# Image token products made with the text gather, in tiles of 128 rows, and fetched back by the fusion stage

## The chip, the cores and the metric

The kernel is one program on one core of a Trainium2 chip. The metric is the device time of one execution in microseconds (us). TensorE multiplies matrices into the banks of PSUM, VectorE, ScalarE and GpSimd (POOL in the rows) work on tiles, and SyncE (SP) mostly issues DMAs; each engine goes through its own list of instructions in order, and semaphores hold them together.

## The reference

The model fuses images and texts early. All numbers are float32; 64 samples, width D = 192.

```
patches = 16x16 patches of x                      # [64, 196, 768]
tok  = patches @ W.T + b                          # image tokens, [64, 196, 192]
img  = concat(class_token, tok) + pos_emb         # [64, 197, 192]
e    = emb[x_txt]; h = e + (e + P)                # text, [64, 77, 192]
2 x: h = batchnorm(h + attention(h)); h = batchnorm(h + (h @ Wf + bf))
h    = concat(img, h)                             # [64, 274, 192]
h    = h + causal linear attention(layernorm(h))  # 4 heads of 64, gate
h    = h + mixture of experts(layernorm(h))       # 16 experts, at most 64 rows of a sample each
```

The change concerns the product `patches @ W.T`, where it is made and how its result gets to the place where the position embedding is added to it.

## The kernel before

It has three stages, one after the other, and each is a block in which every engine has its own list.

**Text** (`text_phase`). It begins with a gather: GpSimd fetches the embedding rows of the texts by indirect DMAs, four texts at a time (line 213), TensorE turns them (lines 353 and 354) and VectorE adds the position rows (lines 495 and 497). TensorE and VectorE wait for `loaded`, nine small DMAs on SP's queue (lines 188 to 197). Then come two layers of attention, batch norm and a feed-forward product over all texts; their first step on ScalarE is a pass over the whole tile `h` (line 317). In the end the texts lie in the tile `txt`.

**Fusion** (`fusion_phase`). A loop of 68 turns, laid out as straight code on every engine, which works on several samples at once: in turn i the image product and the first norm of sample i, queries, keys, values and gate of sample i - 1 (`queries_keys`, `values_gate`), scores, numerators and output product of sample i - 2 (`attend`, `numerators`), and routing of samples i - 3 and i - 4. The sequence is written out by hand in `turn` of each engine. For sample i these steps matter here:

- SP loads the patches (line 686, 594 KB), in the order of its queue behind the stores of an older sample (`store_rows`), and waits for `tok_done` before it overwrites one of two buffers.
- `tokens` (line 825) makes the products in bank 0: twelve of 99 rows x 192 columns, in two chunks of the sequence. It is called in three parts: part 0 after the turning of `ln` (line 971), part 1 after the turning of `o` (line 984), part 2 at the start of the next turn (line 945).
- VectorE adds the position and bias rows to it (line 1073, into `h`), takes the statistics, GpSimd the power (line 748), VectorE makes `ln` (line 1114), TensorE turns it (line 969), VectorE and ScalarE copy it out as `xT` (lines 1129, 809, 810).
- A turn later follow queries and keys in banks 3 to 6 (line 877), whose first instruction waits for `h2_ready` (line 872), since the third piece of the output product lies in bank 3. ScalarE reads them (lines 792, 793), VectorE makes the feature maps (line 1052, `fm`).
- Two turns later: scores, masked by VectorE (line 1027, `masks`), numerators (line 919), `o` (line 1124), its turning (line 979), copies `oT` (lines 1132, 813), the output product (line 991, banks 6 and 3), and the gate and sum on VectorE (lines 1154 to 1159), which release `h2_ready`.
- Three turns later: statistics (lines 1033 to 1041), GpSimd's power (line 736), `ln2` (line 1047), and the routed row `rt` (line 1063), which releases `normed`. TensorE turns `rt` (line 953) between the scores of one sample and the values of another. GpSimd makes `ob` (lines 767, 770) when the router's result is there (line 1150).

**Experts** (`moe_phase`). 153 tiles of 128 routed rows; the down product (line 1359, `m_y`) has 128 x 128 weights and 192 columns.

Of the kernel before, what the change touches and what calls it, by code (L numbers as in the profile page):

```python
# [30 lines left out]
FCOL = 4 * TXT  # L31
FSTEPS = BATCH // 4
# [64 lines left out]
def text_phase(nc, io, txt, ident, sems):  # L97

    with ExitStack() as ctx:
# [37 lines left out]

        ps_s = S.ps("scores", [128, 4, 512])
# [22 lines left out]
        dve_chain, passed_dve, passed_pool = S.sem("dve_chain"), S.sem("passed_dve"), S.sem("passed_pool")  # L161

# [101 lines left out]
        def _(act):  # L264
            act.wait_ge(loaded, 16 * LOADS)
            act.wait_ge(cleared, 4)

# [66 lines left out]
            with act.Fori(0, FSTEPS // 2) as j:  # L334
                for par in range(2):
# [5 lines left out]
                                   scale=aff2[0:D1, 0, 1:2], bias=aff2[0:D1, 1, 1:2]).then_inc(y_ready, 1)  # L341

        @block.tensor
        def _(pe):
# [3 lines left out]
            with pe.Fori(0, BATCH // (2 * GATHERS)) as j:  # L348
                for par in range(2):
                    pe.wait_ge(gathered[par], GATHERS * (16 * j + 16))  # L350
                    for g in range(GATHERS):
                        pe.wait_ge(embedded, 2 * GATHERS * j + par * GATHERS + g + 1)
                        pe.transpose(ps_s[:, g % 2, 0:TXT], rows[:, par, g, 0:D0], ident[0:TXT, 0:TXT])
                        pe.transpose(ps_s[0:D1, g % 2, TXT:2 * TXT], rows[:, par, g, D0:D], ident[0:TXT, 0:TXT]).then_inc(rows_turned, 1)
# [226 lines left out]
def fusion_phase(nc, io, out, txt, ident, rows_dram, table_dram, run, sems):  # L581

    with ExitStack() as ctx:
        S = Scope(nc, ctx, "f")
        S.sem = lambda name: sems.sem(f"f_{name}")
        xk = S.sb("patches", [128, 2, KP, 2 * CH])
        wt = S.sb("w_tok", [128, KP, D])
# [55 lines left out]
        xk_in = [S.sem("xk_in0"), S.sem("xk_in1")]  # L644
        rows_out = [S.sem("rows_out0"), S.sem("rows_out1")]
        slots_out = [S.sem("slots_out0"), S.sem("slots_out1")]
        (tok_done, h_ready, text_ready, var1, rstd1, ln1, xT_turned, xT_lo, xT_hi, qk_done, qk_read, fm,
# [3 lines left out]
             "tok_done", "h_ready", "text_ready", "var1", "rstd1", "ln1", "xT_turned", "xT_lo", "xT_hi", "qk_done",  # L651
# [4 lines left out]
        LOADS = 12  # L656
# [12 lines left out]
        def _(sp):  # L669
# [35 lines left out]
            with sp.Fori(0, (BATCH - LAG - 1) // 2) as j:  # L705
                for k in range(2):
                    store_rows(2 * j + 1 + k, (1 + k) % 2)
                    load_patches(2 * j + LAG + 1 + k, k)
# [856 lines left out]
```

## Time and profile before

| | before |
|---|---|
| runs (3), median and range | 3202.3 us (3199.87 to 3203.62) |
| profiled execution | 3205.91 us, span 3204.1 us |
| mean granted TensorE clock | 0.968 |
| busy, of the span | TensorE 89%, VectorE 61%, GpSimd 43%, ScalarE 28% |
| image products (line 832) | 1,536 instructions |
| text gather | about 2 to 110 us |
| text layers | about 110 to 802 us |
| fusion | about 802 to 2456 us |
| experts | about 2466 to 3204 us |

The shares are means over stages with different limits, so they say little of one stage. In the rows below a line of the timeline begins with the start of an instruction and its time in us; `x24` at its end means that 24 instructions in a row are merged in it, and brackets give how long the engine was idle before it and what ended that.
### The profile page before, as it was taken

What the parts mean: (1) busy time and instruction counts of PE and PEld (TensorE: products, weight loads), DVE (VectorE), ACT (ScalarE), POOL (GpSimd) and SP (SyncE); (2) the same over time, 40 slices, a digit from 0 to 9 for tenths busy, and PEclk for the clock granted to TensorE, in tenths of its full rate; (3) what the DMA queues carried; (4) which work ended last, traced back from release to release, by engine and by line L of the source; (5) the groups of instructions that cost most, each with busy time, mean ns of one, the idle gap of its engine ahead of it and who ended that gap; (6) DMA issues with size and microseconds to landing.
All of it is one profiled execution on the core that took longest, in us unless ns stands there. A gap on an engine that the chain in (4) does not pass through costs nothing. (4 is left out here: it accounts for less than half of the span.)

```text
span 3204.1 us, 83029 instructions
## 1 busy us (share of the span) xinstructions
PE 2854.1 (89%) x30110; PEld 2422.3 (76%) x30111; DVE 1964.9 (61%) x5792; ACT 891.4 (28%) x2390; POOL 1381.3 (43%) x1948
## 2 busy tenths in 40 slices
PE   2688788879699999999999999999993799999998
PEld 1477557754588888888788878888773799999998
DVE  2587668765377777777777777777775233333332
ACT  0356445643122222222222222222220111111111
POOL 6344314330245454445445454445454344444443
PEclk9999999986899999999999999999995899999999
DMA  1000000000211112111211111111212656556653
GB/s 41 15 0 0 1 1 0 0 1 0 72 48 48 48 53 58 48 48 48 63 48 48 48 55 56 48 48 50 61 33 108 209 197 190 191 197 196 191 193 111
DMA packets 122579, 229.99 MB, mean 72 GB/s; under 512 B 44943, under 2 KB 84139, under 8 KB 122120
## 3 DMA queue, kind: packets, MB, share of 16 engines
q1 hardware_dynamic: 73992, 92.42, 9.7%
q10 hardware_dynamic: 22032, 90.25, 8.9%
q0 software_dynamic: 26352, 44.60, 4.1%
q8 instruction: 129, 2.11, 0.3%
q14 instruction: 74, 0.61, 0.1%
HBM read 175.86 MB, written 56.06 MB: 72 GB/s over the span
## 5 line engine op out<-in xcount | busy, mean ns | idle before, releaser
L1359 PE MATMUL m_y<-m_wo,m_hidT 128*128 x1836 | 323.9, 326 | 0.7 <-DVE m_ob L1436 0.7
L832 PE MATMUL f_bank<-f_w_tok,f_patches 128*99 128x192 f32 x1536 | 289.8, 333 | 20.5 <-DMA f_patches<-in_patches 20.5
L1260 POOL DMA_INDIRECT out<-m_ob,m_ids x153 | 158.9, 1038 | 340.7 <-DVE m_ob L1436 335.7
L1359 PEld LDWEIGHTS m_y<-m_wo,m_hidT 128*128 128x128 f32 x1836 | 294.8, 190 | 1.1 <-issue 1.0
L919 PEld LDWEIGHTS f_bank<-f_va,f_at 128*77 128x77 f32 (+2 forms) x3072 | 247.9, 160 | 46.9 <-issue 46.8
L919 PE MATMUL f_bank<-f_va,f_at 128*77 128x65 f32 (+2 forms) x3072 | 255.0, 244 | 21.9 <-ACT f_va L800 21.9
L832 PEld LDWEIGHTS f_bank<-f_w_tok,f_patches 128*99 128x99 f32 x1536 | 239.5, 168 | 21.4 <-issue 20.6
L1424 DVE TENSOR_SCALAR m_hidT<-m_u 128x384 f32<-128x384 f32 x153 | 85.3, 558 | 276.3 <-PE m_u L1348 276.3
L767 POOL TENSOR_SCALAR f_ob<-f_rt 99x192 f32<-99x192 f32 x192 | 147.1, 775 | 244.7 <-DVE f_rt L1150 244.7
L758 POOL DMA_INDIRECT expert_table<-f_tid_i,f_slot x192 | 193.3, 1007 | 111.9 <-DVE f_slot L1108 67.6
L748 POOL TENSOR_TENSOR f_rs<-f_ve,f_minus_half 99x3 f32<-99x3 f32 x64 | 55.2, 862 | 426.3 <-DVE f_ve L1086 426.3
L1342 PE MATMUL m_u<-m_xa,m_wi 128*128 128x128 f32 x1836 | 231.0, 276 | 1.6 <-ACT m_xa L1298 1.6
L1342 PEld LDWEIGHTS m_u<-m_xa,m_wi 128*128 128x128 f32 x1836 | 225.9, 193 | 2.2 <-issue 2.2
L792 ACT ACTIVATE f_e<-f_bank 128x274 f32<-128x274 f32 x256 | 103.1, 403 | 391.1 <-PE f_bank L881 391.1
L1294 ACT ACTIVATE m_hidT<-m_u 128x384 f32<-128x384 f32 x153 | 75.2, 492 | 472.2 <-PE m_u L1348 472.2
L890 PE MATMUL f_bank<-f_wv,f_xT 128*99 128x256 f32 (+1 forms) x768 | 192.9, 386 | 0.0
L1252 POOL DMA_INDIRECT m_rows<-token_rows,m_ids x153 | 155.4, 1016 | 77.1 <-issue 50.4
L1436 DVE SCALAR_TENSOR_TENSOR m_ob<-m_y,m_rows 128x192 f32<-128x192 f32 x153 | 63.9, 418 | 197.1 <-PE m_y L1359 197.1
L1027 DVE TENSOR_TENSOR f_at<-f_bank,f_mask 99x274 f32<-99x274 f32 (+1 forms) x512 | 184.4, 424 | 0.0
L517 DVE RECIPROCAL t_inv<-t_k_bank 128x77 f32<-128x77 f32 (+1 forms) x128 | 112.5, 879 | 87.7 <-PE t_k_bank L399 87.3
L508 DVE TENSOR_REDUCE t_top<-t_scores 77x12 f32<-77x924 f32 x128 | 138.9, 1085 | 27.8 <-PE t_scores L380 27.8
L890 PE MATMUL f_bank<-f_wg,f_xT 128*99 128x192 f32 (+1 forms) x768 | 146.6, 331 | 0.0
(230 smaller groups left out, 6734.7 us busy)
## 6 DMA issues: line engine op xcount, KB each, us to landing
m_wi<-in_wi ACTq DMA_DIRECT2D x153, 576.0 KB
f_patches<-in_patches SPq DMA_DIRECT2D x64, 594.0 KB, 4.4
token_rows<-f_rt SPq DMA_DIRECT2D x64, 150.0 KB
token_rows<-f_rt SPq DMA_DIRECT2D x64, 148.5 KB
m_wo<-in_wo SPq DMA_DIRECT2D x1, 9216.0 KB, 25.4
token_rows<-f_rt SPq DMA_DIRECT2D x64, 116.7 KB
out<-f_ob SPq DMA_DIRECT2D x64, 74.2 KB
out<-f_ob SPq DMA_DIRECT2D x64, 73.5 KB
```

What stands on the lines that cost most here:

```text
L508: dve.tensor_reduce(out=top[:, par, :, :], in_=s, axis=AX.X, op=ALU.max).then_inc(topped, 1)
L517: dve.reciprocal(inv[:, par:1 + 2 * par, :], d_ps[:, par:1 + 2 * par, :]).then_inc(inverted, 1)
L758: pool.indirect_dma_start(out=table_dram, out_offset=bass.IndirectOffsetOnAxis(ap=slot[rows, p2, n:n + 1], axis=0), in_=tid_i[rows, p2, n: ...
L767: mm = pool.tensor_scalar(ob[:, q, n, :], rt[:, q, n, 0:D], rt[:, q, n, 2 * D:2 * D + 1], None, ALU.mult)
L832: mm = pe.matmul(B[0][0:CH, n * D:(n + 1) * D], xk[:, p2, k, n * CH:(n + 1) * CH], wt[:, k, :], start=(k == 0), stop=(k == KP - 1))
L890: return pe.matmul(B[3 + bank][0:CH, col:col + width], xT[rows, p2, level, C_OFF[cc]:C_OFF[cc] + CH], w[rows, level, :], start=start, stop ...
L919: mm = pe.matmul(B[3 + n][0:C_LEN[n], hh * (AD + 1):(hh + 1) * (AD + 1)], at[:, hh, at0:at0 + C_LEN[n]], va[:, p2, jj, hh, :], start=(jj = ...
L1027: dve.tensor_tensor(at[0:CH, hh, lo:hi], B[3 + n % 4][0:CH, 0:hi - lo], mask[:, lo:hi], ALU.mult).then_inc(masked, 1)
L1252: pool.indirect_dma_start(out=g[:, p, :], out_offset=None, in_=rows_dram, in_offset=bass.IndirectOffsetOnAxis(ap=idt[:, p:p + 1], axis=0), ...
L1260: pool.indirect_dma_start(out=out.rearrange("b t n -> (b t) n"), out_offset=bass.IndirectOffsetOnAxis(ap=idt[:, p:p + 1], axis=0), in_=ob[ ...
L1342: pe.matmul(ps_u[f // HC][:, c * TILE:(c + 1) * TILE], wi[:, w, f * 128:(f + 1) * 128], xa[:], start=(c == 0), stop=False, skip_group_chec ...
L1359: mm = pe.matmul(ps_y[:, 0:D], hidT[:, par, f, :], wo[:, ds(e, 1), f, :].rearrange("p e n -> p (e n)"), start=(f == 0), stop=(f == FC - 1))
```

## The change

- In the text stage SP loads the token weights and, for each of 49 pairs of 128-row tiles (256 of the 12,544 patch rows), the patches, into a ring of three. TensorE makes the products of a pair in the former q or k bank, ScalarE copies them out and stores them to a DRAM tensor, `image_rows`. The text rows are turned between the pairs, two texts after each of the first 32.
- The host lays the patches out for it: 49 blocks of 128 partitions x 6 KB, with no empty columns.
- In the fusion stage `tokens` and its three calls are gone, and so are the loads of patches and token weights. SP loads a sample's rows from DRAM into two halves of a tile, two DMAs a sample; a memset of that tile is added. The addition into `h` reads this tile.
- The output product lies in banks 0 and 6 instead of 6 and 3. Queries and keys wait for `vg_ready` at their start and for `h2_ready` only ahead of the last bank.

```diff
@@ text_phase, SP @@
+            def load_patches(u):
+                if u >= IRING:
+                    sp.wait_ge(image_made, u - IRING + 1)
+                sp.dma_start(xk[:, u % IRING, :, :, :].rearrange("p a k t -> p (a k t)"),
+                             io["patches"][u, :, :]).then_inc(patches_in[u % IRING], 16)
+
             sp.dma_start(ids[:], io["ids"]).then_inc(loaded, 16)
+            sp.dma_start(wt[:], io["w_tok"]).then_inc(wt_in, 16)
+            load_patches(0)
...
+            for u in range(1, IPAIRS):
+                load_patches(u)
@@ text_phase, ScalarE @@
+            for u in range(IPAIRS):
+                act.wait_ge(image_made, u + 1)
+                if u >= 2:
+                    act.wait_ge(image_out[u % 2], 16 * (u // 2))
+                act.activation(image[:, u % 2, :, :], (ps_q, ps_k)[u % 2][:, 0:2 * D].rearrange("p (a n) -> p a n", a=2),
+                               ACT.Copy).then_inc(image_copied, 1)
+                act.wait_ge(image_copied, u + 1)
+                act.dma_start(image_dram[u * PAIR:(u + 1) * PAIR, :].rearrange("(a p) n -> p a n", p=128),
+                              image[:, u % 2, :, :]).then_inc(image_out[u % 2], 16)
@@ text_phase, TensorE @@
+            def image_rows(u):
+
+                pe.wait_ge(patches_in[u % IRING], 16 * (u // IRING + 1))
+                if u >= 2:
+                    pe.wait_ge(image_copied, u - 1)
+                for a in range(2):
+                    for k in range(KP):
+                        mm = pe.matmul((ps_q, ps_k)[u % 2][:, a * D:(a + 1) * D], xk[:, u % IRING, a, k, :], wt[:, k, :],
+                                       start=(k == 0), stop=(k == KP - 1))
+                mm.then_inc(image_made, 1)
+
+            for u in range(IPAIRS):
+                image_rows(u)
+                for b in range(2 * u, min(2 * u + 2, BATCH)):
+                    turn_rows(b)
@@ fusion_phase, SP @@
-            def load_patches(b, p2):
-                sp.wait_ge(tok_done, b + 1)
-                carry(sp, passed_sp)
-                sp.dma_start(xk[:, p2, :, :].rearrange("p k t -> p (k t)"),
-                             io["patches"][ds(b, 1), :, :].rearrange("b p n -> (b p) n")).then_inc(xk_in[p2], 16)
+            def load_image(b, p2):
+
+                if not isinstance(b, int) or b >= 2:
+                    sp.wait_ge(h_ready, b)
+                    carry(sp, passed_sp)
+                for n in range(2):
+                    sp.dma_start(image[1 - n:1 - n + IMG // 2, p2, n, :], image_v[ds(b, 1), n, :, :].rearrange("b t n -> (b t) n")).then_inc(image_in[p2], 16)
@@ fusion_phase, TensorE @@
-                if finished:
-                    pe.wait_ge(h2_ready, m - 1)
-                elif attended:
+                if attended:
                     pe.wait_ge(vg_ready, 4 * m)
                 for w, first in ((wq, 0), (wk, 2)):
                     for c in range(2):
+                        if first + c == 3 and finished:
+                            pe.wait_ge(h2_ready, m - 1)
...
-                if a:
-                    tokens(i, p2, 2)
...
-                if following:
-                    tokens(i + 1, q2, 0)
...
-                if following:
-                    tokens(i + 1, q2, 1)
...
-                        bank, col = (B[6], n * D) if n < 2 else (B[3], 0)
+                        bank, col = (B[0], n * D) if n < 2 else (B[6], 0)
@@ fusion_phase, VectorE @@
-                    dve.wait_ge(tok_done, i + 3)
-                    dve.tensor_tensor(h[:, p4, 0:2, :], B[0][0:CH, 0:2 * D].rearrange("p (c n) -> p c n", c=2), posb[:],
-                                      ALU.add).then_inc(h_ready, 1)
+                    dve.wait_ge(image_in[p2], 32 * (i // 2 + 1))
+                    dve.tensor_tensor(h[:, p4, 0:2, :], image[:, p2, :, :], posb[:], ALU.add).then_inc(h_ready, 1)
```

## Rows read from the trace of the kernel before

**Rows 1.** Windows: busy us (and instructions) per engine; clock, DMA share, GB/s

```profile
0.00:110.00 110.00, 26.43 (x128) 15.49 (x129) 30.16 (x141) 0.02 (x1) 66.45 (x87) 1.00 0.18 40
1000.00:2300.00 1300.00, 1242.51 (x9776) 1051.99 (x9776) 979.52 (x3560) 335.04 (x998) 637.53 (x733) 1.00 0.18 52
2498.00:3204.00 706.00, 695.16 (x5814) 656.97 (x5814) 221.69 (x612) 117.50 (x306) 312.18 (x304) 0.99 0.57 183
```

**Rows 2.** Timeline of the gather: start, us, engine, line, operation, idle before

```profile
9.67 0.19 DVE L481 TENSOR_SCALAR t_ids_low<-t_ids 77x64 f32<-77x64 int32 x1 [0.20 <-DMA t_hv<-in_ones]
...
19.03 0.39 PE L353 MATMUL t_scores<-g_ident,t_rows 77*128 77x77 f32 x1 [19.03 <-DMA t_rows<-in_emb,t_ids_now]
...
109.50 0.34 PE L354 MATMUL t_scores<-g_ident,t_rows 77*64 77x77 f32 x1
...
110.53 1.28 ACT L317 ACT_TABLE_LOAD   x1 [110.40 <-DVEq L500]
```

**Rows 3.** Timeline of one expert tile, TensorE: down product and what follows

```profile
2801.78 2.12 PE L1359 MATMUL m_y<-m_wo,m_hidT 128*128 x12
2803.74 1.50 PE L1342 MATMUL m_u<-m_xa,m_wi 128*128 128x128 f32 x12
```

**Rows 4.** Timeline of a full fusion turn, TensorE

```profile
1495.56 1.09 PE L877 MATMUL f_bank<-f_xT,f_wq 128*128 128x274 f32 x4
...
1518.38 2.17 PE L832 MATMUL f_bank<-f_w_tok,f_patches 128*99 128x192 f32 x12
1520.39 1.09 PE L877 MATMUL f_bank<-f_xT,f_wq 128*128 128x274 f32 x4
```

**Rows 5.** Timeline of the same turn, VectorE

```profile
1498.56 0.79 DVE L1052 SCALAR_TENSOR_TENSOR f_qk<-f_e,f_r 128x274 f32<-128x274 f32 x2
1499.85 1.03 DVE L1052 SCALAR_TENSOR_TENSOR f_qk<-f_e,f_r 128x274 f32<-128x274 f32 x2 [0.49 <-ACT f_r L793]
...
1502.15 1.07 DVE L1063 SCALAR_TENSOR_TENSOR f_rt<-f_ln,f_rms,f_lnw 99x192 f32<-99x192 f32 x3
...
1515.23 0.44 DVE L1132 COPY f_oT<-f_bank 128x274 f32<-128x274 f32 x1 [1.21 <-PE f_bank L979]
```

**Rows 6.** Timeline of turns 63 and 64: TensorE, then VectorE, then GpSimd

```profile
2383.43 0.68 PE L979 MATMUL f_bank<-g_ident,f_o 99*128 99x99 f32 x6 [0.98 <-ACT f_xT L810]
2384.73 2.17 PE L991 MATMUL f_bank<-f_wo,f_oT 128*99 128x192 f32 x12 [0.63 <-DVE f_oT L1132]
...
2388.75 1.16 PE L877 MATMUL f_bank<-f_xT,f_wq 128*128 128x274 f32 x4 [1.47 <-DVE f_h L1159]
...
2371.07 1.07 DVE L1063 SCALAR_TENSOR_TENSOR f_rt<-f_ln,f_rms,f_lnw 99x192 f32<-99x192 f32 x3
...
2384.14 0.44 DVE L1132 COPY f_oT<-f_bank 128x274 f32<-128x274 f32 x1 [1.21 <-PE f_bank L979]
...
2390.01 0.65 DVE L1041 TENSOR_SCALAR f_ve<-f_mv 99x3 f32<-99x3 f32 x1
...
2392.54 1.61 DVE L1052 SCALAR_TENSOR_TENSOR f_qk<-f_e,f_r 128x274 f32<-128x274 f32 x4
...
2395.41 1.07 DVE L1063 SCALAR_TENSOR_TENSOR f_rt<-f_ln,f_rms,f_lnw 99x192 f32<-99x192 f32 x3
...
2389.24 1.40 POOL L770 TENSOR_TENSOR f_ob<-f_ob,f_rt 99x576 f32<-99x576 f32 x1
```

**Rows 7.** Head of the fusion stage: timeline, then the window 822 to 826

```profile
821.79 6.30 PE L832 MATMUL f_bank<-f_w_tok,f_patches 128*99 128x192 f32 x24 [20.48 <-DMA f_patches<-in_patches]
828.20 0.56 DVE L1073 TENSOR_TENSOR f_h<-f_bank,f_pos_bias 99x384 f32<-99x384 f32 x1 [11.84 <-PE f_bank L832]
...
822.00:826.00 4.00, 4.00 (x13) 3.64 (x14) 0.00 (x0) 0.00 (x0) 0.00 (x0) 0.50 0.03 9
```

**Rows 8.** Windows of text fetches and a bulk load; page's DMA issues, us to landing

```profile
30.00:100.00 70.00, 19.80 (x96) 11.61 (x96) 17.83 (x96) 0.00 (x0) 49.08 (x60) 1.00 0.19 40
2471.00:2476.00 5.00, 0.00 (x0) 0.00 (x0) 4.93 (x3) 0.00 (x0) 0.00 (x0) 0.50 0.95 413
...
f_patches<-in_patches SPq DMA_DIRECT2D x64, 594.0 KB, 4.4
```

More of the change, by code:

```diff
@@ L136, in text_phase @@
         tb = S.sb("tb", [128, 2, 2, FCOL])
+        wt = S.sb("w_tok", [128, KP, D])
+        xk = S.sb("patches", [128, IRING, 2, KP, 128])
+        image = S.sb("image", [128, 2, 2, D])
         ps_s = S.ps("scores", [128, 4, 512])
@@ L347, in _, with turn_rows @@
             pe.sem_inc(rows_turned, 2 * GATHERS)
[L348 to L354, printed above, removed]
+            pe.wait_ge(wt_in, 16)
+            def turn_rows(b):
+                par, g = (b // GATHERS) % 2, b % GATHERS
+                if g == 0:
+                    pe.wait_ge(gathered[par], 16 * GATHERS * (b // (2 * GATHERS) + 1))
+                pe.wait_ge(embedded, b + 1)
+                pe.transpose(ps_s[:, g % 2, 0:TXT], rows[:, par, g, 0:D0], ident[0:TXT, 0:TXT])
+                pe.transpose(ps_s[0:D1, g % 2, TXT:2 * TXT], rows[:, par, g, D0:D], ident[0:TXT, 0:TXT]).then_inc(rows_turned, 1)
+            def image_rows(u):
[11 more added lines that the diff above has]
+                    turn_rows(b)
             def project(pair, par):
@@ L578, in carry, with fusion_phase @@
     engine.sem_inc(sem, 1)
-def fusion_phase(nc, io, out, txt, ident, rows_dram, table_dram, run, sems):
+def fusion_phase(nc, io, out, txt, ident, image_dram, rows_dram, table_dram, run, sems):
     with ExitStack() as ctx:
@@ L586, in fusion_phase @@
         S.sem = lambda name: sems.sem(f"f_{name}")
-        xk = S.sb("patches", [128, 2, KP, 2 * CH])
-        wt = S.sb("w_tok", [128, KP, D])
+        image = S.sb("image", [CH, 2, 2, D])
         posb = S.sb("pos_bias", [CH, 2, D])
@@ L716, in _ @@
             pool.memset(pad_ids[:], NO_ROW).then_inc(made, 1)
+            for t in (image,):
+                pool.memset(t[:], 0.0).then_inc(made, 1)
             for t in (h, th, den):
@@ L822, in _ @@
             pe.wait_ge(made, MADE)
-            pe.sem_inc(tok_done, 2)
-            def tokens(i, p2, part):
-                if part == 0:
-                    pe.wait_ge(h_ready, i + 1)
-                    pe.wait_ge(xk_in[p2], 16 * ((i - p2) // 2) + 16 if isinstance(i, int) else 8 * (i - p2) + 16)
-                n, runs = ((0, range(0, KP // 2)), (0, range(KP // 2, KP)), (1, range(KP)))[part]
-                for k in runs:
-                    mm = pe.matmul(B[0][0:CH, n * D:(n + 1) * D], xk[:, p2, k, n * CH:(n + 1) * CH], wt[:, k, :],
-                                   start=(k == 0), stop=(k == KP - 1))
-                if part == 2:
-                    mm.then_inc(tok_done, 1)
             def turned(source):
@@ L939, in turn @@
                 q2 = 1 - p2
-                following = not isinstance(i, int) or i + 1 < BATCH
-                if isinstance(i, int) and i == 0:
-                    tokens(0, 0, 0)
-                    tokens(0, 0, 1)
-                if a:
-                    tokens(i, p2, 2)
                 if b1:
```

41 lines of the change are left out of this document (25 added, 16 removed).

## The prediction

> **What bounds the kernel now.** I read the windows by stage first, then the timeline of one fusion turn, then the drain of the fusion loop. In the gather stage TensorE works 26 of 110 us; in the fusion stage it is busy 1242.5 of 1300 us (96%), VectorE 75%; in the last stage TensorE is full [rows 1]. So the change carries work from a stage where TensorE waits into one of the stages where it seems to be the bound. What has to be found out is what the gather stage costs once it holds the products, and whether a fusion turn gets shorter by what TensorE sheds. In the gather stage the indirect fetches of GpSimd set the pace: the first rows are turned at 19.03, the last end at 109.50 + 0.34 = 109.84 [rows 2]. A steady fusion turn lasts 1520.39 - 1495.56 = 24.83 us, and its 24 image products (12 of the program, each issued as two) stand in three places (part 0, 1 and 2 of `tokens`): six instructions after the turning of `ln`, six after the turning of `o`, and twelve at the end, which fill the time from 1518.38 to 1520.39 [rows 4].
>
> **What the gather stage costs afterwards.** 12,544 rows in 128-row tiles are 49 pairs of tiles, each 12 products, so 24 instructions, 1,176 instead of 1,536. An instruction of this very shape (128x128 weights, 192 columns) is in the last stage: twelve `m_y` from 2801.78 to 2803.74, 0.163 us each at a granted clock of 0.99 to 1.00, the 2.4 GHz level [rows 1, 3]. A pair is 24 x 0.163 = 3.92 us. Where the granted clock reads 0.50 (1.2 GHz), 13 of the old products took 4.00 us, 0.31 each [rows 7]; I use that for the first pair only, since afterwards TensorE has no long gap.
> Start: TensorE waits for all nine small loads, which VectorE saw complete at 9.67 [rows 2]; 576 KB of weights and 768 KB of patches now stand ahead of them on SP's queue, so I take 10.5 (bounds 9.7 and 13). The first pair, cold at the start, ends about 17; the first text rows, at 19.03 so far, come about 1 us later behind those loads, at 20. From there 48 pairs take 48 x 3.92 = 188.2 and the 128 text transposes some 0.08 each (an estimate: 77 of 192 columns of 0.163 are 0.065, and a little for the change of operands), together 10. Another 2 us for the clock after the gap. The end: 20 + 188 + 10 + 2 = 220, which is 110 us after 109.84. The text gathers (64 texts turned between 19.03 and 109.84) now run behind two pairs for every four and are hidden.
> What follows must go through ScalarE in order: one more copy and one DMA issue (I allow 0.6 us for both) stand ahead of its `h` pass, but its table load of 1.28 us, the only one of the program, moves into the stage [rows 2]; I count -0.7. The other copies of ScalarE lie in time in which it did nothing (idle until 110.40 [rows 2]); without that cover each would add the same.
> DMA of a pair: 768 KB in, 192 KB out, 116 KB of text rows. A bulk load showed 413 GB/s at a share of 0.95, so 435 at full share; the text gathers 40 GB/s at 0.19, 211 at full share, and I give the 768-byte stores that rate too [rows 8]. That is 786/435 + 315/211 = 3.3 us of the 4.2 us of a pair. A load may take two pair times, 8 us, with the ring of three; the 594 KB load so far landed in 4.4 [rows 8], 5.7 when scaled. So it is hidden, at 0.78 of the queues. Bounds of this stage: +104 (0.160 us an instruction, earliest start, no clock loss) to +125 (0.3 us more a pair for shared queues).
>
> **What a fusion turn gives back.** Taken as TensorE time, the 24 instructions are 24 x 0.1635 = 3.9 us of 24.83. But each of the three groups stands in front of a wait, and the drain of this very kernel shows what stands behind them. In its turn 63 there is no following image, so the first two groups are absent, and the third is absent ahead of turn 64. TensorE then waits there 0.98 us for `xT` from ScalarE, 0.63 for `oT` from VectorE and 1.47 for `h2` [rows 6]. A turn without products can be measured from `normed` (end of line 1063) to the next: 2371.07 + 1.07 = 2372.14 to 2395.41 + 1.07 = 2396.48, 24.34 us, against 24.83 in a full turn. **The products are worth 0.49 us a turn, not 3.9.**
> Where it goes: from `normed` to the `oT` copy (line 1132) it is 1515.23 - 1503.22 = 12.01 us with products and 2384.14 - 2372.14 = 12.00 without [rows 5, 6]. This half is TensorE's own dense work on three other images, ended by the wait for `xT`, and the first group lies wholly in that wait. From the `oT` copy to the next `normed` it is 12.82 against 12.34. This half belongs to VectorE: output product, gate, norm statistics, GpSimd's power, `ln2`, four feature maps, four masks, line 1063. Of the gain, 0.2 is the second group, and 0.71 is the feature maps' wait for ScalarE (0.49 idle and a pair of 1.03 instead of 0.80; in turn 64 four took 1.61 without a stop); 0.4 to 0.5 is lost again, because the earlier statistics meet GpSimd's `ob` addition: line 1041 took 0.65 and ended with line 770 at 2390.64 [rows 5, 6].
> The other edits of the turn: the output products' move to banks 0 and 6 lets the queries start about 1.5 us before `h2` is there, yet in turn 64, where they did wait, the feature maps already ran without a stop, so it adds nothing; if that is wrong it is worth at most those 1.5. The `h` addition keeps its 384 columns and now waits for two row loads of 73.5 KB. They are asked for in the order of SP's queue behind the stores of an older image, which already stood before the patch load; they have over a turn, 24 us, where 594 KB needed 4.4 [rows 8]. I cost them at nothing. If they were late, that addition, the statistics and the turning of `ln` would all be late with them.
> Full turns: from `normed` of turn 3 to that of turn 63 are 60 intervals, 60 x 0.49 = 29 us; the last ones are like this already. Bounds of a turn: 0.2 (only the second group) and 0.95 (the 0.71 comes through too).
> Head of the stage: so far the first 24 products run from 821.79 on for 6.30 us and the `h` addition starts at 828.20 [rows 7]. The rows should land near 819 (bounds 817.5 and 822, after one more memset of about 0.7), 9 us earlier. The 24 of the end of turn 0, between 3.9 and 6.3 us at the two clocks, taken as 5.6, and 3.9 in turn 1 go too, less about 1 us of wait each, so 4.6 and 2.9; TensorE, no longer warmed by them, gives back some 2.5 at the lower clock [rows 7]. I take 14 (bounds 9 and 17).
>
> **Sum.** +110 - 0.7 - 29 - 14 = +66 us. The profiled execution took 3205.9 us (span 3204.1); that is 3.6 above the median of the runs, 3202.3. Set against the median: 3268 us.
>
> **The rivals.**
> *Every fusion turn gets shorter by its TensorE work.* Then 24.83 - 3.92 = 20.9 us, 60 x 3.92 = 235 back, +110 - 0.7 - 235 - 14 = -140, 3062 us: faster. For it: TensorE at 96%. Against it: turn 63, measured. It decides from (110 - 15)/60 = 1.6 us saved a turn. The Trainium skill, "Perfetto Trace Analysis", section "Identifying the Most-Contended Engine", says to take the engine of the highest occupancy first; by that rule this rival would be the forecast, and the trace speaks against it here. 4%.
> *No collision with GpSimd.* If `ob` clears before the statistics in steady turns, a turn saves 0.92 and the sum is +40: 3242 us. Against it: lines 767 and 770 wait for line 1150, which follows line 1132 on VectorE and so hangs on the same `oT` as the gate, and the order of turn 64 should come back in each turn. 12%.
> *The patch loads set the pace of the gather stage.* With 5.7 us a pair, one load at a time, the stage ends 49 x 1.45 = 71 us later: 3339 us. It decides as soon as a pair's transfers take over 4.2 us, so if bulk loads with stores and gathers beside them run under some 290 GB/s. For it: 1.1 MB a pair, about 260 GB/s, is more than the 183 of the last stage [rows 1]. Against it: a share of 0.78. 10%.
> *The change brings the fusion turn nothing* (waits simply take the products' place): 3268 + 29 = 3297. 4%.
>
> **How the numbers follow.** The forecast has 70%. With the unknown costs (gather stage 104 to 125, turn 0.2 to 0.95, head 9 to 17) it goes from 3240 to 3300, which takes in the second and the last rival; the faster rival and the slow loads stay outside. 3242 to 3300. A difference of 0.2%, 6 us, is about what a measurement of this kernel can tell from none. Faster by more: 4% for the first rival and a little for a sum of small errors, 0.05; within: 0.02; slower: 0.93.
>
> **What would show it.** In the gather stage: TensorE at over 90%, pairs 4.2 us apart up to the last text row and 3.9 after it, its end near 220, no long waits on patches. In a fusion turn: a period of 24.3, TensorE waiting about 1 us for `xT`, 0.6 for `oT`, and 1 to 2 us between the scores of the first and the second half for the masks; four feature maps in 1.6 us, and line 1041 near 0.65 beside line 770. A period under 23.2 would undo the forecast, as would pairs over 4.6 us.

## The result and the profile after

| | before | after |
|---|---|---|
| runs, median and range | 3203.0 us (4 runs, 3199.9 to 3204.6) | 3470.7 us (4 runs, 3467.0 to 3475.3) |
| ratio to before, 95% interval | | 1.084 (1.082 to 1.086) |
| profiled execution | 3205.9 us, span 3204.1 | 3467.0 us, span 3465.2 |
| mean granted clock | 0.968 | 0.903 |
| first `normed` (VectorE, line 1096 after) starts at | 881.5 us | 980.8 us |
| `normed` to `normed`, mean of 60 turns | 24.83 (24.82 to 24.84) | 27.49 (25.82 to 28.87) |

The changed kernel is slower, as forecast, but by 268 us and not by 66; the time lies far outside the range. The windows of the kernel after, with the columns of [rows 1], say in which stage:

```profile
0.00:220.00 220.00, 204.76 (x1298) 203.81 (x1300) 33.13 (x143) 24.82 (x50) 66.04 (x87) 0.98 0.81 242
1100.00:2600.00 1500.00, 1277.58 (x8906) 1036.23 (x8904) 1043.16 (x3703) 348.54 (x1039) 699.54 (x766) 0.86 0.10 30
2758.00:3465.00 707.00, 695.97 (x5814) 657.61 (x5814) 221.67 (x612) 117.19 (x306) 311.29 (x305) 0.99 0.56 183
```

The gather stage is full of TensorE work at a clock of 0.98, the experts are as before [rows 1], and in the fusion stage the granted clock, 1.00 before, is 0.86. The timeline of the gather stage after (TensorE, then ScalarE) answers to [rows 2]:

```profile
10.24 5.57 PE L400 MATMUL t_q_bank<-t_w_tok,t_patches 128*128 128x192 f32 x24 [10.24 <-DMA t_hv<-in_ones]
...
28.27 4.11 PE L400 MATMUL t_q_bank<-t_w_tok,t_patches 128*128 128x192 f32 x24
...
32.48 4.11 PE L400 MATMUL t_k_bank<-t_w_tok,t_patches 128*128 128x192 f32 x24
...
217.11 4.06 PE L400 MATMUL t_q_bank<-t_w_tok,t_patches 128*128 128x192 f32 x24
...
227.47 0.40 PE L414 MATMUL t_q_bank<-t_hqk,t_wqk 64*128 64x154 f32 x1 [2.43 <-POOL t_hv L243]
...
15.92 1.28 ACT L294 ACT_TABLE_LOAD   x1 [15.78 <-PE t_q_bank L400]
...
980.78 1.07 DVE L1096 SCALAR_TENSOR_TENSOR f_rt<-f_ln,f_rms,f_lnw 99x192 f32<-99x192 f32 x3
```

The same places in the kernel before, and the longest wait of TensorE in its full turn:

```profile
117.40 0.40 PE L361 MATMUL t_q_bank<-t_hqk,t_wqk 64*128 64x154 f32 x1
...
881.49 1.07 DVE L1063 SCALAR_TENSOR_TENSOR f_rt<-f_ln,f_rms,f_lnw 99x192 f32<-99x192 f32 x3
...
1508.07 3.93 PE L919 MATMUL f_bank<-f_va,f_at 128*99 128x65 f32 x48 [0.35 <-ACT f_va L800]
```

Pairs start 32.48 - 28.27 = 4.21 us apart, the last ends at about 221, and the first query product of the text layers comes at 227.47 where it came at 117.40: 110.1 us. The head of the fusion stage gave back 110.1 - (980.78 - 881.49) = 10.8 us up to the first `normed`. So the terms of the sum for the gather stage, the table load and the head hold within 4 us, and the loss sits in the 60 turns: 60 x (27.49 - 24.83) = +160 instead of -29. TensorE in one of them (line 1014 turns `o`, 1024 is the output product, 920 the queries, 903 the scores, 933 the values), beside [rows 4, 6]:

```profile
1503.08 1.05 PE L903 MATMUL f_bank<-f_qk 64*99 64x274 f32 x4 [1.86 <-DVE f_at L1060]
...
1506.04 2.54 PE L933 MATMUL f_bank<-f_wv,f_xT 128*99 128x256 f32 x6
...
1517.81 0.68 PE L1014 MATMUL f_bank<-g_ident,f_o 99*128 99x99 f32 x6 [0.98 <-ACT f_xT L866]
1519.11 4.13 PE L1024 MATMUL f_bank<-f_wo,f_oT 128*99 128x192 f32 x12 [0.63 <-DVE f_oT L1164]
...
1523.80 1.89 PE L920 MATMUL f_bank<-f_xT,f_wq 128*128 128x274 f32 x4
```

The waits are those of turn 63 of before to the hundredth, 0.98 for `xT` and 0.63 for `oT` [rows 6]. What follows them is not: the twelve instructions of the output product took 2.17 us there and take 4.13 here. The same holds behind the wait for the masks, 1.86 us between the two halves of the scores: the first six value products take 2.54 us (1.48 in the next turn, where that wait is 0.23). The clock (sixth column of numbers behind the length, PE clock) in windows of 3 us:

```profile
1503.00:1506.00 3.00, 2.63 (x18) 2.29 (x19) 3.00 (x11) 0.00 (x0) 0.74 (x1) 0.80 0.00 0
1506.00:1509.00 3.00, 3.00 (x12) 2.27 (x11) 2.75 (x16) 0.68 (x2) 0.51 (x1) 0.63 0.00 0
...
1515.00:1518.00 3.00, 2.02 (x25) 1.87 (x24) 1.20 (x4) 0.78 (x2) 0.41 (x1) 1.00 0.01 0
1518.00:1521.00 3.00, 2.37 (x12) 2.07 (x11) 1.79 (x9) 0.90 (x3) 0.30 (x1) 0.57 0.00 0
1521.00:1524.00 3.00, 3.00 (x18) 2.70 (x17) 0.72 (x2) 0.00 (x0) 2.92 (x4) 0.50 0.00 0
```

Twice in this turn TensorE goes to 1.2 GHz, each time behind waits that the full turn of the kernel before does not have. Theory A is therefore: the longer turn is the clock, and it fell because the waits are empty. Rival B: row fetches, new banks or the later `h2` wait lengthen the turn, and the clock only follows.

### The profile page after: what moved, and what is told of

It reads as the page before. It is cut to its first block and busy times, and to the rows that moved or that the text cites. A ratio compares the mean times of both kernels' runs of the same rounds, so it can differ in the third digit from the quotient of the medians.

```text
span 3465.2 us, 82595 instructions
## 1 busy us (share of the span) xinstructions
PE 2998.6 (87%) x29750; PEld 2527.2 (73%) x29751; DVE 1992.7 (58%) x5792; ACT 914.0 (26%) x2439; POOL 1417.9 (41%) x1949
## 5 line engine op out<-in xcount | busy, mean ns | idle before, releaser
L1024 PE MATMUL f_bank<-f_wo,f_oT 128*99 128x192 f32 x768 | 228.7, 477 | 40.2 <-DVE f_oT L1164 40.2
L933 PE MATMUL f_bank<-f_wv,f_xT 128*99 128x256 f32 (+1 forms) x768 | 262.6, 492 | 0.0
L1024 PEld LDWEIGHTS f_bank<-f_wo,f_oT 128*99 128x99 f32 x768 | 191.0, 259 | 65.0 <-ACT f_oT L869 49.5
L903 PE MATMUL f_bank<-f_qk 64*99 64x274 f32 x512 | 112.8, 434 | 102.5 <-DVE f_at L1060 101.0
L933 PEld LDWEIGHTS f_bank<-f_wv,f_xT 128*99 128x99 f32 (+1 forms) x768 | 155.7, 219 | 52.1 <-issue 17.0
```

What stands on the lines that cost most here:

```text
L933: return pe.matmul(B[3 + bank][0:CH, col:col + width], xT[rows, p2, level, C_OFF[cc]:C_OFF[cc] + CH], w[rows, level, :], start=start, stop ...
L1024: mm = pe.matmul(bank[0:CH, col:col + D], oT[:, k, C_OFF[n]:C_OFF[n] + CH], wo[:, k, :], start=(k == 0), stop=(k == 1))
```

## The experiments

Times are medians; a turn is the mean of the 60 intervals from `normed` to `normed` in the profiled execution, with the shortest and longest; the clock is the mean over a stretch of steady turns, 1,250 to 1,500 us long.

| kernel | us | ratio (95%) | turn, us | clock |
|---|---|---|---|---|
| before | 3203 | 1 | 24.83 (24.82 to 24.84) | 1.00 |
| after | 3470.7 | 1.084 (1.082 to 1.086) | 27.49 (25.8 to 28.9) | 0.86 |
| twelve idle products a turn | 3303.7 | 1.031 (1.029 to 1.032) | 24.82 (24.81 to 24.83) | 1.00 |
| six, in the `xT` and `oT` waits | 3300.5 | 1.029 (1.027 to 1.031) | 25.05 (24.0 to 27.0) | 0.96 |
| six, in the mask wait | 3379.9 | 1.055 (1.053 to 1.057) | 26.01 (24.2 to 26.8) | 0.92 |
| nine, three in each wait | 3256.6 | 1.017 (1.015 to 1.018) | 24.01 (24.0 to 24.3) | 1.00 |
| three, one in each wait | 3356.6 | 1.047 (1.045 to 1.050) | 25.66 (24.2 to 27.0) | 0.93 |
| nine, `h2` wait put back | 3337.8 | 1.042 (1.040 to 1.044) | 25.39 (24.7 to 26.3) | 0.97 |
| before, products thinned | 3222.3 | 1.006 (1.005 to 1.008) | 25.26 (24.3 to 28.3) | 0.97 |
| before, gather work added | 3324.8 | 1.038 (1.036 to 1.039) | 24.82 (24.81 to 24.83) | 1.00 |
| half of the change | 3228.5 | 1.008 (1.006 to 1.009) | 24.63 (24.0 to 27.0) | 0.97 |
| half, and the mask wait filled | 3186.4 | 0.995 (0.993 to 0.997) | 24.00 (23.97 to 24.01) | 1.00 |
| before, third group in the mask wait | 3321.8 | 1.036 (1.034 to 1.038) | 26.76 (25.5 to 27.3) | 0.96 |
| the same, with bank 5 | 3156.6 | 0.985 (0.984 to 0.987) | 24.03 (23.98 to 24.43) | 1.00 |

### Twelve idle products put back

```diff
+            def filler(n, bank=0):
+                for _ in range(n):
+                    pe.matmul(B[bank][0:CH, 0:D], wo[:, 0, 0:CH], wo[:, 1, :], start=True, stop=True, skip_group_check=True)
...
                     turned(ln).then_inc(xT_turned, 1)
+                    filler(3)
...
                     mm.then_inc(oT_turned, 1)
+                    if a:
+                        filler(3)
...
                     counts(i - 3)
+                if a and b2:
+                    filler(6, 3)
```

> The changed kernel with twelve products a turn put back at the three places where the token products stood (three behind the turning of x, three behind the turning of o, six behind the counts), of the same shape, their results read by nobody. Theory A (TensorE, relieved of its products, is found idle in its waits and granted 1.2 GHz for parts of each turn): the granted clock of the fusion stage returns from 0.86 to 0.98 or more, the turn from 27.5 to 24.3-25.3 us, and 60 turns give back 130 to 190 us of the 3467, so 3275 to 3335 us in spite of more work. Rival B (the longer turn comes from the row fetches, the new banks or the later h2 wait): the turn stays at 27 us or grows, 3450 to 3500 us.

3303.7 us, the turn 24.82, in all 60 intervals between 24.81 and 24.83. The window of the stage:

```profile
1100.00:2400.00 1300.00, 1242.53 (x9778) 1052.19 (x9778) 977.59 (x3561) 334.88 (x998) 635.61 (x733) 1.00 0.12 33
```

The clock is back at 1.00, TensorE is as busy as before [rows 1], and work that nobody uses makes the kernel 167 us faster. Rival B falls: row fetches, banks and the late `h2` wait are all in this kernel, and its turn is that of before.

### Only some of the waits filled

The first edit without its last place; six in the mask wait alone (just before the score with n = 4 in `attend`); and three, three and three:

```diff
+                            if n == 4 and projected:
+                                filler(6)
                             if n >= 4:
                                 pe.wait_ge(masked, 8 * m + n - 3)
```

> The changed kernel with only the six products put back that stood behind the two waits in the second half of the turn (three behind the turning of x, three behind the turning of o); the six behind the counts stay out. Their results are read by nobody. Theory A: the output product, 4.13 us at 1.2 GHz in the changed kernel, comes back to 2.1 us. A1, the waits for xT and oT alone make the clock fall: the whole turn is back at 24.3 to 24.8 us, 3270 to 3305 us. A2, the wait for the masks between the halves of the scores makes a fall of its own: the transposes and the values behind it stay slow, the turn is 25 to 26.5 us, 3315 to 3410 us. Rival B (row fetches, banks, h2 wait): 27 us and more, 3450 to 3500 us.

> The changed kernel with six products read by nobody in one place alone: between the two halves of the scores, where TensorE waits 1.6 to 1.9 us for VectorE's masks. Theory A2 (two falls of the clock in a turn, each with its own wait): the transposes and the values behind the scores come back to 2.4 GHz, while the output product behind the waits for xT and oT stays at 4.1 us; the turn is 25.3 to 26.5 us, 3335 to 3410 us. Rival A1 (one fall feeds the other): the whole turn is mended, 24.0 to 24.8 us, 3260 to 3305 us. If the products do nothing but lengthen the wait: 27.5 us and more, 3467 us or above.

> The changed kernel with nine products a turn read by nobody: three behind the turning of x, three behind the turning of o, three between the halves of the scores, so each of the waits in which the clock fell is filled. In the run with the first six alone the turns were 24.0 us wherever the clock held and 25.1 to 27.0 us where it fell in the wait for the masks. Theory A: the clock holds in every turn, each takes 24.0 us, which is 60 x 3.49 = 209 us off the changed kernel, 3258 us (3250 to 3270). Rival: the 24.0 us turns are short for another reason, such as the distance between the queues, and the mixture stays: 3290 to 3320 us.

3300.5, 3379.9 and 3256.6 us. The first time lies in the range of A1, not of A2; it varied from 3291.7 to 3318.2, and the profiled execution is the longest. Its turns are those of A2, a mixture: 27 of 60 take 24.0 us, the others up to 27.0. The second time is A2 too, and the third is theory A to within 2 us. TensorE with the `xT` and `oT` waits filled (values of one turn, output product, then scores of the next), and with the mask wait filled (values, output product):

```profile
1009.48 2.80 PE L933 MATMUL f_bank<-f_wv,f_xT 128*99 128x256 f32 x6
...
1023.97 2.11 PE L1032 MATMUL f_bank<-f_wo,f_oT 128*99 128x192 f32 x12
...
1033.23 1.05 PE L903 MATMUL f_bank<-f_qk 64*99 64x274 f32 x4 [1.24 <-DVE f_at L1068]
```

```profile
1610.45 1.48 PE L940 MATMUL f_bank<-f_wv,f_xT 128*99 128x256 f32 x6
...
1622.47 3.57 PE L1031 MATMUL f_bank<-f_wo,f_oT 128*99 128x192 f32 x12 [0.63 <-DVE f_oT L1171]
```

Each filled wait mends what stands behind it, and the unfilled one keeps its fall: 2.11 us for the output product beside 2.80 for the values, then 1.48 beside 3.57. With all three filled every turn takes 24.0 to 24.3 us. With the mask wait alone filled, the clock did not fall in six of the 60 turns; this is one of them:

```profile
1454.63:1478.86 24.23, 21.67 (x175) 17.91 (x175) 18.85 (x69) 6.37 (x19) 13.39 (x14) 1.00 0.12 34
```

So a turn at 2.4 GHz takes 24.23 us with the `xT` and `oT` waits empty and 24.0 with them filled, and the clock's part of the changed kernel is 60 x (27.49 - 24.23) = 196 to 60 x (27.49 - 24.01) = 209 us. The kernels without products and with nine differ by 214.

### One product in each wait

```diff
-                    filler(3)
+                    filler(1)
...
-                        filler(3)
+                        filler(1)
...
-                                filler(3)
+                                filler(1)
```

> The changed kernel with one product read by nobody in each of the three waits, three in place of nine. How little keeps the clock is open. Theory A: the turn is 24.0 us wherever the granted clock stays at 2.4 GHz and over 25 us where it does not, so the time lies between the 3257 us of nine products and the 3471 us of none, with a clock of the stage between 0.86 and 1.00; I take 3300 to 3400 us. Rival (the time follows the number of products, not the clock): shorter than with nine, below 3250 us.

3356.6 us at a clock of 0.93: shorter than with none, longer than with nine. Nine of the 60 turns took under 24.5 us. The rival falls: by it the time would have been shorter than with nine. All 51 falls of the clock in these turns begin at or right behind the wait for the masks, 1.1 to 1.2 us long here, and none behind the wait of 0.63 us for `xT`.

### The products of the kernel before, thinned

```diff
-                n, runs = ((0, range(0, KP // 2)), (0, range(KP // 2, KP)), (1, range(KP)))[part]
+                n, runs = ((0, range(0, 1)), (0, range(1, 1)), (1, range(1)))[part]
...
-                                   start=(k == 0), stop=(k == KP - 1))
+                                   start=(k == 0), stop=True)
```

> The kernel before, with its banks, its waits and its patch loads, but one of the six k-steps of each token product, so 4 instead of 24 matrix instructions a turn (the other five k-steps of the tokens are left out). No product is made in the gather stage and no row is fetched. Theory A (clock): the turn grows by about as much as in the changed kernel, to 26.5-27.5 us, the clock of the stage falls below 0.9, and with 60 turns at +1.7 to +2.7 us and the head about 14 us shorter the time is 3290 to 3350 us, slower than the kernel that does the work. Rival B (fetches, banks, h2 wait): the turn is 24.3 us as the forecast read off the drain, 3160 us.

3222.3 us, between the two. 45 of the 60 turns took 24.3 us, the others up to 28.3. VectorE and GpSimd, then TensorE in a short turn; last, TensorE in a long one:

```profile
1627.89 0.65 DVE L1041 TENSOR_SCALAR f_ve<-f_mv 99x3 f32<-99x3 f32 x1
...
1624.19 2.84 POOL L767 TENSOR_SCALAR f_ob<-f_rt 99x192 f32<-99x192 f32 x3 [3.79 <-DVE f_rt L1150]
...
1646.95 2.16 PE L991 MATMUL f_bank<-f_wo,f_oT 128*99 128x192 f32 x12 [0.63 <-DVE f_oT L1132]
```

```profile
883.62 3.63 PE L991 MATMUL f_bank<-f_wo,f_oT 128*99 128x192 f32 x12 [0.63 <-DVE f_oT L1132]
```

The short turn is the forecast's in length and in its second half: 24.34 us, 0.63 for `oT`, line 1041 at 0.65 beside GpSimd's `ob`. The long one, 28.0 us, has the same wait for `oT` and the slow output product. So 24.34 was right for a turn at 2.4 GHz, and within one program the turns that fell to 1.2 GHz took 3.7 us more. I had expected nearly every turn to fall, and three of four did not. The number of products does not explain that: one product in each wait is six instructions a turn, against four here, and held the clock in nine turns only. But there every fall came at the mask wait, which the short turns here do not have; here the falls came at the waits for `xT` and `oT` and at that for `h2`, 15 each.

### The gather work alone

The gather stage of the changed kernel, with the patches in a second layout of its own, and the fusion stage of the kernel before, whole; against the kernel before:

```diff
-            text_phase(nc, io, txt, ident, S)
+            text_phase(nc, io, txt, ident, image_dram, S)
             fusion_phase(nc, io, out, txt, ident, rows_dram, table_dram, run, S)
```

> The fusion stage of the kernel before, whole, behind the gather stage of the changed kernel: every token product is made twice, the rows of the gather stage are stored and read by nobody. The first term of the forecast by itself: +110 us from the gather stage and nothing from the turns, which stay at 24.8 us, so 3313 us (3307 to 3320). If the gather work cost the fusion stage something as well (a colder start, another layout of memory), it would be over 3325 us.

3324.8 us, about 120 more than before and 5 over the range. The first `normed` starts at 991.44, 110.0 us later, and the turns are 24.82: up to there it is the term of the forecast. The rest shows in the expert stage, in one stretch of 100 us where TensorE (busy, clock, DMA share, GB/s) is not full, and in the timeline of it:

```profile
2755.00:2855.00 100.00, 96.56 (x790) 0.97 0.57 181
```

```profile
2780.65 2.90 PE L1395 MATMUL m_u<-m_xa,m_wi 128*128 128x128 f32 x12 [3.44 <-issue]
```

TensorE stood still for 3.44 us with nothing in the profile that it waited for. What that was stays open; it lies outside the fusion turns.

### The `h2` wait put back

Nine idle products, and the wait for `h2` in front of the first query product, as in the kernel before:

```diff
-                if attended:
+                if finished:
+                    pe.wait_ge(h2_ready, m - 1)
+                elif attended:
                     pe.wait_ge(vg_ready, 4 * m)
...
-                        if first + c == 3 and finished:
-                            pe.wait_ge(h2_ready, m - 1)
```

> The changed kernel with the nine products a turn read by nobody that held the clock (24.0 us a turn, 3257 us), and with the wait for h2 put back in front of the first query product, so the new banks of the output product bring nothing to the queries. Forecast's reading (the queries' earlier start adds nothing): 24.0 us, 3250 to 3265 us. Rival (the new banks are what makes 24.0 of the 24.34 us that turns without products took with the old banks): 24.34 us, 60 x 0.34 = 20 us more, 3270 to 3285 us.

3337.8 us, worse than both readings. Turns of 24.7 and 26.3 us take turns; queries and keys (line 927) of a 26.3 and of a 24.7:

```profile
1605.75 1.16 PE L927 MATMUL f_bank<-f_xT,f_wq 128*128 128x274 f32 x4 [1.54 <-DVE f_h L1201]
...
1607.87 2.19 PE L927 MATMUL f_bank<-f_xT,f_wk 128*128 128x274 f32 x4
...
1632.05 1.16 PE L927 MATMUL f_bank<-f_xT,f_wq 128*128 128x274 f32 x4 [1.54 <-DVE f_h L1201]
...
1633.80 1.19 PE L927 MATMUL f_bank<-f_xT,f_wk 128*128 128x274 f32 x4
```

With the clock held the wait costs 24.70 - 24.00 = 0.70 us a turn, and of two equal waits of 1.54 us one is followed by a fall (keys 2.19 us) and one is not. So in a kernel whose other waits are filled, starting the queries before `h2` is worth something.

### Half of the change

The second piece of each image (rows 99 to 196) is made in the gather stage, 25 pairs in place of 49; the six products of the first piece stay in the `xT` and `oT` waits. The second kernel adds four small idle products in the mask wait.

```diff
-IPAIRS = BATCH * IMG // PAIR
+IPAIRS = -(-BATCH * (IMG // 2) // PAIR)
...
-                for b in range(2 * u, min(2 * u + 2, BATCH)):
+                for b in range(u * BATCH // IPAIRS, (u + 1) * BATCH // IPAIRS):
...
+                for k in (range(0, KP // 2), range(KP // 2, KP))[part]:
+                    mm = pe.matmul(B[0][0:CH, 0:D], xk[:, p2, k, :], wt[:, k, :], start=(k == 0), stop=(k == KP - 1))
...
-                    dve.tensor_tensor(h[:, p4, 0:2, :], image[:, p2, :, :], posb[:], ALU.add).then_inc(h_ready, 1)
+                    dve.tensor_tensor(h[:, p4, 1, :], image[:, p2, :], posb[:, 1, :], ALU.add)
+                    dve.tensor_tensor(h[:, p4, 0, :], B[0][0:CH, 0:D], posb[:, 0, :], ALU.add).then_inc(h_ready, 1)
```

> Half of the change, with the whole computation: the rows 99 to 196 of each sequence (the second piece of the image tokens) are made in the gather stage, in 25 pairs of 128-row tiles in place of 49; the products of the first piece (six a turn) stay in the fusion stage behind the turning of x and of o, where they fill the two waits. Gather stage: 25 pairs at 3.9 us and the 64 text rows at 0.155 us end at about 118 us, so 0 to 8 us later than before. Head of the fusion stage: half of the cold products gone, -7 us. Theory A2 (the mask wait still drops the clock in some turns, as in the run with six products in the two waits, whose turns averaged 25.1 us): 60 x +0.2, so 3200 to 3225 us. Rival (the clock holds, turns of 24.0 us): -50 us, 3150 to 3165 us.

> The kernel with half of the change and four small products read by nobody (128x99 by 128 columns) between the halves of the scores. Theory A: every wait in which the clock fell is filled, the turn is 24.0 us throughout, -50 us from 60 turns, -7 us from the head, +0 to +8 us from the gather stage: 3145 to 3165 us, faster than the kernel before. Rival (products in the mask wait do not hold the clock, or the token products with their loads need 24.8 us a turn whatever the clock does): 3195 to 3225 us.

3228.5 and 3186.4 us, the first just above its range, the second between its two. The turns came as theory A has them, a mixture without the mask wait filled and 24.00 us with it. The gather stage did not: in the second kernel the first query product of the text layers came at 153.66, 36 us later than before, and the first `normed` at 909.45, 28 us later and not about as early. Its text rows (TensorE), and the start of two fetch groups (GpSimd):

```profile
95.29 4.11 PE L400 MATMUL t_k_bank<-t_w_tok,t_patches 128*128 128x192 f32 x24
...
126.31 0.37 PE L390 MATMUL t_scores<-g_ident,t_rows 77*128 77x77 f32 x1 [2.20 <-DMA t_rows<-in_emb,t_ids_now]
...
84.36 0.18 POOL L231 COPY t_ids_now<-t_ids_ok 77x4 int32 x1 [4.91 <-PE t_scores L391]
```

TensorE waits for rows, and GpSimd, 4.91 us, for TensorE to turn the rows of the buffer that it wants to fill. I had added up the TensorE work only; with pairs of 4.1 us between the texts and two buffers of four texts, these waits let the fetches and the products hold each other up.

### All products in the fusion stage, the third group in the mask wait

The kernel before without any gather work; six products move from the end of the turn into the mask wait. In the second kernel the third piece of the output product also moves from bank 3 to bank 5, so that only the keys wait for `h2`.

```diff
-                if a:
+                if a and not b2:
                     tokens(i, p2, 2)
...
+                            if n == 4 and between:
+                                between()
                             if n >= 4:
...
-                    attend(i - 2, p2, projected=b1)
+                    attend(i - 2, p2, projected=b1, between=(lambda: tokens(i, p2, 2)) if a else None)
...
+                        if first + c == 2 and finished:
+                            pe.wait_ge(h2_ready, m - 1)
...
-                        bank, col = (B[6], n * D) if n < 2 else (B[3], 0)
+                        bank, col = (B[6], n * D) if n < 2 else (B[5], 0)
```

> The kernel before with all its token products in the fusion stage and no work in the gather stage; only the third group, six products, moves from the end of the turn, where the queries wait behind it, into the wait between the halves of the scores. Theory A (what a turn costs is the chain of VectorE and the clock, not TensorE's sum): the products fill a wait of 1.6 us that is there anyway and hold the clock; the turn is 24.34 us as in the thinned kernel's undisturbed turns, 60 x 0.49 = 29 us less, 3175 us (3150 to 3185). Rival (TensorE is full: a product costs its 0.33 us wherever it stands): the turn stays at 24.8 us or grows by the length that does not fit into the wait, 3200 to 3230 us.

> The same kernel as the one with the third group between the halves of the scores, with the third piece of the output product in bank 5 and not in bank 3, so that the two query products start without h2 and only the key products wait for it. Theory A: 24.0 us a turn as in the changed kernel with its waits filled, 60 x 0.83 = 50 us less than before, 3153 us (3145 to 3165). Rival (the banks bring nothing): the same as with bank 3, 3175 us.

3321.8 and 3156.6 us: a miss, and theory A. TensorE with bank 3, then with bank 5 (lines 879 queries and keys, 832 token products; the window is two turns with bank 3):

```profile
1598.22 1.16 PE L879 MATMUL f_bank<-f_xT,f_wq 128*128 128x274 f32 x4 [1.55 <-DVE f_h L1161]
...
1600.06 2.19 PE L879 MATMUL f_bank<-f_xT,f_wk 128*128 128x274 f32 x4
...
1625.48 1.16 PE L879 MATMUL f_bank<-f_xT,f_wq 128*128 128x274 f32 x4 [1.54 <-DVE f_h L1161]
...
1627.24 1.19 PE L879 MATMUL f_bank<-f_xT,f_wk 128*128 128x274 f32 x4
...
1607.54:1658.90 51.36, 46.96 (x377) 39.48 (x376) 37.66 (x137) 12.75 (x38) 24.33 (x28) 1.00 0.17 50
```

```profile
1614.95 1.17 PE L879 MATMUL f_bank<-f_xT,f_wq 128*128 128x274 f32 x4
...
1616.72 1.19 PE L879 MATMUL f_bank<-f_xT,f_wk 128*128 128x274 f32 x4
...
1620.55 2.19 PE L832 MATMUL f_bank<-f_w_tok,f_patches 128*99 128x192 f32 x12
```

Taken from the end of the turn, the products uncover the `h2` wait, and the miss has two parts. In 19 of the 60 turns the clock did not fall; two of them fill the window above, 51.36 us, so 25.68 each, 1.34 more than forecast and 0.85 more than before, at 2.4 GHz throughout: the `h2` wait and the products in the mask wait now stand one behind the other. In the other 41 turns the clock fell behind the `h2` wait and a turn took up to 27.28 us, which makes 1.08 more in the mean. So theory A's price of this turn was wrong even without the clock, and the rival, by which the turn grows by what does not fit into the wait, was right in part. With the banks changed nothing waits there, the products fill the mask wait, and the turn is 24.03 us with all twelve products in it. This kernel beats both: some 47 us faster than before, 314 faster than after.

## Why the prediction went wrong, step by step

- **Gather stage, +110: right.** 110.1 us, pairs 4.21 us apart, no long waits for patches at a DMA share of 0.81 and 242 GB/s; the rival of the patch loads did not come. (The 290 GB/s under which it was to come do not follow from 1.1 MB in 4.2 us; that is 260.) The table load moved as said.
- **Head, -14: nearly.** 10.8 us to the first `normed` by the query product's delay (within the bounds of 9 and 17).
- **Fusion turns, -29: wrong; this is the step that failed.** "The products are worth 0.49 us a turn, not 3.9" was read off one turn of the drain and multiplied by 60. As the cost of their work it was sound: the thinned kernel repeats that turn, 24.34 us, 45 times, and with the new banks it is 24.23. The waits came as forecast, too: 0.98 for `xT`, 0.63 for `oT`, 1.86 for the masks. But the turn was measured while the clock stood at 2.4 GHz, and the forecast took for granted that it stays there in a row of such turns; it allowed for the low clock only behind a long gap ("since afterwards TensorE has no long gap"), and no rival was about the clock in the turn. I had read the waits as time that the products hide in, and not asked what the products do for the engine that waits. The drain could not have shown it: windows of the kernel before, from turn 63 into 64, the rest of turn 64, and turn 65, which lacks the queries and keys as well, with its wait for the masks:

```profile
2371.00:2396.00 25.00, 20.83 (x172) 17.13 (x171) 19.61 (x71) 6.12 (x18) 13.20 (x14) 1.00 0.09 26
2396.00:2413.00 17.00, 14.04 (x132) 12.35 (x130) 10.12 (x44) 2.79 (x8) 8.27 (x8) 1.00 0.01 2
2413.50:2433.50 20.00, 17.05 (x95) 16.17 (x96) 9.90 (x42) 1.32 (x4) 8.77 (x12) 0.50 0.11 32
...
2415.82 1.58 PE L860 MATMUL f_bank<-f_qk 64*99 64x274 f32 x4 [3.21 <-DVE f_at L1027]
```

  In the one turn that lacks the products and nothing else the clock held. It fell in turn 65, at a wait of 3.21 us that no full turn has. The term measured +160: -36 to -49 for turns that would take 24.23 or 24.01 us at 2.4 GHz, and +196 to +209 for the clock. No run has a row of turns with the old banks and no product at all; the thinned kernel is the nearest.
- **The rule that bears on it.** The Trainium skill, "TensorE: Matmul & The Clock Gate", section "HAM oscillation — how this bites in real kernels", tells of waits that come back in each round of a loop and bring the low clock back with them, so that its cost is paid in each round; the section behind it, "A second HAM failure mode: psum-queue depth-cycling", adds that short idle times between groups of products can do it too. This case's trace agrees that the cost comes back in each round, some 3.3 to 3.5 us a turn, and that waits of 0.63 to 1.86 us do it; the waits in the first section's example are longer, some 3 to 5 us. Neither section gives a price for this turn, but they would have named the rival that I had left out.
- **No collision with GpSimd (a rival, 24.83 - 0.92 = 23.9 us a turn): came true where the `oT` wait is filled.** In the thinned kernel the collision is there (`ob` 2.84 us, line 1041 at 0.65) and the turn is 24.34, and it is there in the six turns at 2.4 GHz with the mask wait alone filled (2.83 and 0.65, turn 24.23). What meets is the third `ob` product and VectorE's sum into `h`, not the statistics: where that sum begins 0.03 us before it, the product takes 1.33 us, and where it begins 0.13 us after, 0.76. With three products in the `oT` wait VectorE's gate, ahead of the sum, begins 2.95 us behind the start of its `oT` copy and not 2.79, the two no longer meet, and the turn is 24.0. GpSimd and VectorE of the kernel with bank 5:

```profile
1613.97 2.26 POOL L767 TENSOR_SCALAR f_ob<-f_rt 99x192 f32<-99x192 f32 x3 [3.80 <-DVE f_rt L1152]
1616.32 1.45 POOL L770 TENSOR_TENSOR f_ob<-f_ob,f_rt 99x576 f32<-99x576 f32 x1
...
1617.91 0.17 DVE L1043 TENSOR_SCALAR f_ve<-f_mv 99x3 f32<-99x3 f32 x1
```

  `ob` ends at 1617.77 and the statistics' last step stands behind it, 0.17 us. I put the order of turn 64 down as fixed; 0.16 us moved it.
- **The banks add nothing: right for a turn with few products, wrong once they fill the other waits.** With products in front of the queries a turn takes 24.82 us with either set of banks. At 2.4 GHz and with the `oT` wait empty it is 24.34 with the old banks (thinned) and 24.23 with the new. With nine idle products in the other waits, queries that wait for `h2` cost 0.70 us a turn at 2.4 GHz, and the clock falls in 26 of 60 turns.
- **Row fetches at nothing: right.** They are in the kernels with twelve and with nine idle products, whose turns are 24.82 and 24.01.
- **TensorE's work sets the turn (the fast rival): wrong.** The thinned kernel has 20 instructions fewer in a turn, and its short turns are 0.5 us shorter; the kernel with bank 5 has all 24 and turns of 24.03, 0.8 shorter.

## What to carry to other kernels

An engine's work inside a wait is free in time but may be what keeps that engine's clock up. Before moving products out of waits, price the loop at both clock levels, and make the clock a rival of its own. One turn of the drain that already lacks the products is not enough to rule it out: here it ran at 2.4 GHz, and the turns of the changed kernel did not. If the waits can't be removed, move work into them: here six products shifted from a place where they delayed the queries into the wait for the masks, with one bank changed so that no new wait opened, gave 1.5%, where moving all of them out of the stage cost 8.4%. Without the change of bank the same shift cost 3.6%.

## What the runs showed of the hardware

- In each of the 60 turns of the changed kernel TensorE stood at 1.2 GHz for 5.6 to 11.8 us. The falls began at waits of 0.98 and 0.63 us with six transposes between them, in all 60 turns, and at nearly all of the 54 waits of 1.5 to 2.2 us for the masks. In other kernels the same waits were sometimes followed by no fall (two waits of 1.54 us, keys at 2.19 and at 1.19 us), so the turns of one kernel come in kinds, such as 24.7 and 26.3, or 24.34 and 28.0. What decides between them is not shown, nor whether it is the waits alone or also the transposes beside them.
- Products whose results nobody reads made a kernel up to 214 us faster.
- GpSimd's third `ob` product took 0.76 us, but 1.2 to 1.3 us in every turn in which VectorE's sum into `h` had begun up to 0.2 us before it (45 of 60 turns of the thinned kernel, all 60 with one product in each wait, none with three idle products in the `oT` wait). At 2.4 GHz such a turn was some 0.23 us longer (24.23 against 24.0).
